# An mLSTM stage with gate quantities along the free axis and a decay logarithm summed by TensorE, in four-step groups

### Which function is being tuned?

```python
def _mlstm_head(q, k, v, ig, fg, eps=1e-06):
    s, dh = q.shape
    log_f = jax.nn.log_sigmoid(fg)
    cs = jnp.concatenate([jnp.zeros((1, 1)), jnp.cumsum(log_f, axis=0)], axis=0)
    log_d = jnp.where(jnp.tri(s, dtype=bool), (cs - cs.T)[1:, 1:] + ig.T, neg)
    m = jnp.max(log_d, axis=-1, keepdims=True)
    d = jnp.exp(log_d - m)
    c = q @ (k.T / jnp.sqrt(dh)) * d
    n = jnp.maximum(jnp.sum(c, axis=-1, keepdims=True), jnp.exp(-m))
    return c / (n + eps) @ v
...
gate_in = jnp.concatenate((q, k, v), axis=-1)
ig = (gate_in @ igate_kernel + igate_bias).swapaxes(-1, -2)[..., None]
fg = (gate_in @ fgate_kernel + fgate_bias).swapaxes(-1, -2)[..., None]
...
var = jnp.mean(jnp.square(h), axis=-1, keepdims=True)
h = (h * jax.lax.rsqrt(var + 1e-06)) * (1.0 + rms_scale)
```

### What does the change do?

- Gate logits are made with the gate columns on partitions and the tokens on the free axis: the gate weights, each of 8 columns copied into rows of a 32-row block per tile, are the stationary side and the 128 tokens of a tile the moving side (16 products of 128x128 in place of 8 products of 128x8).
- The logarithm of the forget gate (four ScalarE activations and one VectorE addition), its cumulative sum, the key term and the running maximum are now 128 x 128 arrays on VectorE and ScalarE (two scans for a group); the TensorE products with the triangular matrix and those of the turned rows are gone. The row maximum is turned once, by one transposition.
- The decay logarithm is a TensorE sum of the key part and the query part, each split into a rounded and a low part, and the mask, for each tile with 32 contracted rows; ScalarE reads it from PSUM. VectorE's addition of the key term is gone, and its spread operand is 128 x 256 once in place of 128 x 512 twice.
- A group takes four steps instead of three, the order of parts on every engine is new, and the last steps are interleaved with the first six steps of the causal attention instead of four.

```diff
         def gates(g):
+            if g == 0:
+                pe.wait_ge(t["s_made"], t["made"])
             pe.wait_ge(s_qT, g + 1)
             pe.wait_ge(s_ctxT[g % NB], loaded(g))
-            for j in range(GT):
-                at = slice(j * P, (j + 1) * P)
-                pe.matmul(ps_gate[:, j, :], qT[:, g % 2, at], t["gate_q"], start=True, stop=False,
-                          skip_group_check=True)
-                mm = pe.matmul(ps_gate[:, j, :], ctxT[:, g % NB, at], t["gate_kv"][:], start=False, stop=True,
-                               skip_group_check=True)
+            for n, x in ((0, qT[:, g % 2, :]), (1, ctxT[:, g % NB, :])):
+                for out, gate in ((ps_igate, 0), (ps_fgate, 1)):
+                    for j in range(GT):
+                        mm = pe.matmul(out[j * ROWS:(j + 1) * ROWS, :], gate_w[:, n, gate, :], x[:, j * P:(j + 1) * P],
+                                       start=(n == 0 and gate == 0), stop=(n == 1), skip_group_check=True)
             mm.then_inc(s_gate, 1)
 
-        def sums(g):
-            pe.wait_ge(s_logf, g + 1)
+        def turn_m(g):
+            pe.wait_ge(s_m, g + 1)
             if g == 0:
                 pe.wait_ge(w["q"], N)
                 pe.wait_ge(w["prods"], 2 * N)
             wait(pe, s_floor, g)
-            pe.matmul(ps_small[:, C0:C0 + 2 * GH].rearrange("p (n x) -> p n x", n=2), c("tri"),
-                      logf[:, 0:GH].unsqueeze(1).broadcast_to([P, 2, GH]), start=True, stop=True,
-                      skip_group_check=True)
-            for n in range(4):
-                s = n % 2
-                out = ps_small[heads(n), U0:U0 + SEQ]
-                pe.matmul(out, igate[rows(s), :], c("ident")[rows(s), rows(s)], start=False, stop=False,
-                          skip_group_check=True)
-                mm = pe.matmul(out, logf[rows(s), :], c("tri")[rows(s), rows(s)], start=False, stop=True,
-                               skip_group_check=True)
-            mm.then_inc(s_uT, 1)
-
-        def negm(g):
-            pe.wait_ge(s_u, g + 1)
-            pe.wait_ge(s_scan, g + 1)
-            for s in range(2):
-                mm = pe.matmul(ps_small[rows(s), M0:M0 + GH], umaxT[heads(s), :], c("pick")[heads(s), :],
-                               start=False, stop=True, skip_group_check=True)
-            mm.then_inc(s_neg, 1)
-
-        def decay_logs(g, b):
-            pe.wait_ge(s_spread, 2 * g + b + 1)
+            pe.transpose(ps_m, m[:], c("ident")).then_inc(s_mT, 1)
+
+        by_head = ps_decay.rearrange("p b (h j t) -> p b h j t", h=MH, t=SEQ)
+
+        def decay_logs(g):
+            pe.wait_ge(s_keys, g + 1)
+            pe.wait_ge(s_spread, g + 1)
             if g == 0:
                 pe.wait_ge(w["v"], N)
                 pe.wait_ge(w["k"], N)
-            wait(pe, s_dlog, 2 * g + b - 1)
-            pe.matmul(ps_decay[b], t["ident16"][:], t["keyquery16"][:], start=True, stop=False,
-                      skip_group_check=True)
-            pe.matmul(ps_decay[b], t["seqrow_r"][:], spread[:, 8 * b:8 * b + 8, :], start=False, stop=True,
-                      skip_group_check=True).then_inc(s_mbc, 1)
+            wait(pe, s_decay, 2 * g)
+            for first in range(2):
+                for b in range(2):
+                    j = 2 * b + first
+                    mm = pe.matmul(by_head[:, b, :, first, :], keys[heads(j), :], spread[heads(j), :, :],
+                                   start=(first == 0), stop=(first == 1), skip_group_check=True)
+                for b in range(2) if first == 0 else ():
+                    pe.matmul(ps_decay[:, b, :], eye16[rows(b), :, :], t["keyquery16"][rows(b), :, :], start=False,
+                              stop=False, skip_group_check=True).then_inc(s_masked, 1)
+                if first == 0:
+                    pe.wait_ge(s_masked, 2 * (g + 1))
+            mm.then_inc(s_dlog, 1)
 
         def scores(g):
...
         def step(i, parts):
-            if 1 in parts and live(i, 1, N):
-                decay_logs(i - 1, 0)
-            if 1 in parts and live(i, 0, N):
+            if 0 in parts and live(i, 1, N):
+                gates(i - 1)
+            if 1 in parts and live(i, 2, N):
+                output(i - 2)
+            if 2 in parts and live(i, 0, N):
                 turn(i)
-            if 1 in parts and live(i, 1, N):
-                negm(i - 1)
-                decay_logs(i - 1, 1)
-            if 1 in parts and live(i, 0, N):
-                gates(i)
-            if 1 in parts and live(i, 1, N):
+            if 3 in parts and live(i, 1, N):
+                turn_m(i - 1)
                 scores(i - 1)
-            if 2 in parts and live(i, 0, N):
-                sums(i)
-            if 3 in parts and live(i, 1, N):
-                output(i - 1)
+                decay_logs(i - 1)
         return step
...
+        def forget_parts(g):
+            if g == 0:
+                act.wait_ge(t["s_made"], t["made"])
+            act.wait_ge(s_gate, g + 1)
+            act.activation(fabs[:], ps_fgate, ACT.Abs, bias=t["gate_bias"][:, 1:2]).then_inc(s_fabs, 1)
+            wait(act, s_logf, g)
+            act.activation(fneg[:], ps_fgate, ACT.Relu, bias=neg_bias[:], scale=-1.0).then_inc(s_fneg, 1)
+
+        def forget_log(g):
             act.wait_ge(s_fabs, g + 1)
             act.activation(fexp[:], fabs[:], ACT.Exp, scale=-1.0).then_inc(s_fexp, 1)
             act.wait_ge(s_fexp, g + 1)
-            wait(act, s_logf, g)
             act.activation(fln[:], fexp[:], ACT.Ln, bias=one).then_inc(s_fln, 1)
 
+        def other_seq(g):
+            act.wait_ge(s_umax, g + 1)
+            wait(act, s_whole, g)
+            act.activation(other[:], umax[:, SEQ:P], ACT.Identity, bias=row("key"),
+                           scale=row("second")).then_inc(s_other, 1)
+
+        def key_low_rows(g):
+            act.wait_ge(s_u, g + 1)
+            wait(act, s_keys, g)
+            for s in range(2):
+                act.activation(low[:, s * SEQ:(s + 1) * SEQ], u[:, s * SEQ:(s + 1) * SEQ], ACT.Identity,
+                               bias=row(("first", "second")[s]), scale=row("key_low")).then_inc(s_lowk, 1)
+
+        def query_low_rows(g):
+            act.wait_ge(s_whole, g + 1)
+            wait(act, s_queries, g)
+            act.activation(low[:, P:P + SEQ], umax_of, ACT.Identity, scale=row("query_low")).then_inc(s_lowq, 1)
+
         def lower_bound(g):
-            act.wait_ge(s_neg, g + 1)
-            act.activation(floor[:], ps_small[:, M0:M0 + GH], ACT.Exp).then_inc(s_floor, 1)
...
         def step(i, parts):
+            if 0 in parts and live(i, 3, N):
+                head_rms(i - 3)
+            if 0 in parts and live(i, 2, N):
+                decays(i - 2, 0)
+                decays(i - 2, 1)
             if 0 in parts and live(i, 0, N):
                 norm_rstd(act, nm, eps, i)
+            if 1 in parts and live(i, 1, N):
+                forget_parts(i - 1)
+                forget_log(i - 1)
+            if 1 in parts and live(i, 0, N):
                 input_norm(i)
-            if (0 if i == LAST else 1) in parts and live(i, 2, N):
+            if 2 in parts and live(i, 3, N):
+                norm_rstd(act, ny, eps, i - 3)
+            if 2 in parts and live(i, 1, N):
+                other_seq(i - 1)
+                key_low_rows(i - 1)
+                query_low_rows(i - 1)
+            if 2 in parts and live(i, 3, N):
+                output_norm(i - 3)
+            if 3 in parts and live(i, 2, N):
                 squares(i - 2)
-            if 1 in parts and live(i, 0, N):
+            if 3 in parts and live(i, 0, N):
                 turned(i)
-            if 1 in parts and live(i, 2, N):
-                head_rms(i - 2)
-            if 1 in parts and live(i, 1, N):
-                decays(i - 1, 0)
-                decays(i - 1, 1)
+            if 3 in parts and live(i, 1, N):
                 lower_bound(i - 1)
-            if 2 in parts and live(i, 0, N):
-                forget(i)
-            if 2 in parts and live(i, 2, N):
-                norm_rstd(act, ny, eps, i - 2)
-                output_norm(i - 2)
         return step
...
+            dve.tensor_tensor(logf[:], fneg[:], fln[:], ALU.add).then_inc(s_logf, 1)
+            dve.wait_ge(s_logf, g + 1)
+            dve.tensor_tensor_scan(total[:], c("carry"), logf[:], 0.0, ALU.mult, ALU.add).then_inc(s_total, 1)
...
+            dve.scalar_tensor_tensor(out=u, in0=ps_igate, scalar=t["gate_bias"][:, 0:1], in1=total[:], op0=ALU.add,
+                                     op1=ALU.add).then_inc(s_u, 1)
+            dve.wait_ge(s_u, g + 1)
+            wait(dve, s_other, g)
+            dve.tensor_tensor_scan(umax[:], c("seqstart"), u, 0.0, ALU.add, ALU.max).then_inc(s_umax, 1)
+
+        def largest(g):
+            dve.wait_ge(s_umax, g + 1)
+            wait(dve, s_mT, g)
+            dve.tensor_tensor(m[:], umax[:], total[:], ALU.subtract).then_inc(s_m, 1)
...
```

(143 more changed lines are left out.)

177 lines of the change are left out of this document (68 added, 109 removed).

### Where does the old version spend its time?

The page is one execution under the profiler, slowest core; times in us unless marked ns, Lnnn a source line. Parts: engine busy times, 40 slices in busy tenths (PEclk is TensorE's granted clock), DMA queues, the critical chain, the costliest instruction groups (busy, mean ns, idle before and its releaser), DMA issues.

```text
span 823.6 us, 23876 instructions
## 1 busy us (share of the span) xinstructions
PE 756.5 (92%) x8912; PEld 585.1 (71%) x8920; DVE 665.2 (81%) x1488; ACT 494.1 (60%) x1156; POOL 550.9 (67%) x586
## 2 busy tenths in 40 slices
PE   4899767999878999999997999999999999987996
PEld 1455456888756878887886788768788888865885
DVE  3798635777677999999996689699999999986894
ACT  4665213666547777777775443467777777764442
POOL 3688633433477888888886247388888888874350
PEclk9999755555588999999999699999999999998999
DMA  9300001121100000000000000000000000000101
GB/s 293 59 1 1 0 1 24 44 40 28 57 1 2 2 3 2 2 3 3 2 3 2 2 1 1 1 2 2 3 2 3 3 2 4 2 3 1 38 28 39
DMA packets 27840, 14.59 MB, mean 18 GB/s; under 512 B 17792, under 2 KB 25088, under 8 KB 27728
## 3 DMA queue, kind: packets, MB, share of 16 engines
q1 hardware_dynamic: 27056, 12.32, 5.6%
q10 hardware_dynamic: 672, 0.76, 0.3%
HBM read 10.97 MB, written 2.10 MB: 16 GB/s over the span
## 4 chain that ended last, share of the span: by engine, by line
POOL 34%; issue 21%; PE 19%; DVE 7%; ACT 3%; POOLq 1%; DVEq 0%; ACTq 0%
POOL c_rot L1293 12%; POOL c_rsum L1303 11%; POOL c_pnorm L1284 8%; PE ps L1396 5%; PE ps L1371 3%; PE ps L690 3%; PE ps L1373 2%; PE ps L1372 2%; POOL c_ssc L1278 2%; POOL X L941 1%; DVE yn_stats L131 1%; PE ps L1413 1%; PE ps L1405 1%; DVE f_h L1475 1%; POOLq L69 1%
## 5 line engine op out<-in xcount | busy, mean ns | idle before, releaser
L1303 POOL TENSOR_TENSOR c_rsum<-c_rcos,c_rsin 128x512 f32<-128x512 f32 x128 | 161.0, 1280 | 15.3 <-DVE c_rsin L1209 15.3
L1293 POOL TENSOR_TENSOR c_rot<-c_rsum,c_inv 128x512 f32<-128x512 f32 x128 | 130.8, 1043 | 8.8 <-ACT c_inv L1163 5.3
L1208 DVE TENSOR_TENSOR c_rcos<-ps,c_costab 128x512 f32<-128x512 f32 x128 | 87.8, 686 | 32.8 <-ACT c_sq L1138 32.3
L1284 POOL TENSOR_TENSOR c_pnorm<-c_prob,c_sinv 128x512 f32<-128x512 f32 x64 | 66.7, 1042 | 40.7 <-DVE c_sinv L1248 40.7
L1029 PE MATMUL ps<-wqkv_hi,c_x_hi 128*128 128x512 f32 x192 | 88.5, 461 | 3.7 <-DVE c_x_lo L1235 3.4
L1138 ACT ACTIVATE c_sq<-ps 128x512 f32<-128x512 f32 x128 | 75.3, 589 | 20.9 <-PE ps L1031 18.8
L1209 DVE TENSOR_TENSOR c_rsin<-ps,c_sintab 128x512 f32<-128x512 f32 x128 | 86.9, 679 | 0.0
L1144 ACT ACTIVATE c_qkT<-ps 128x512 f32<-128x512 f32 x128 | 76.2, 595 | 4.0 <-PE ps L1115 3.9
L1030 PE MATMUL ps<-wqkv_lo,c_x_hi 128*128 128x512 f32 x192 | 77.4, 403 | 0.0
L1240 DVE TENSOR_REDUCE c_ss<-c_sq 128x16 f32<-128x1024 f32 x64 | 77.3, 1208 | 0.0
L1031 PE MATMUL ps<-wqkv_hi,c_x_lo 128*128 128x512 f32 x192 | 77.1, 401 | 0.0
(11 more groups left out here) (189 smaller groups left out, 1931.1 us busy)
## 6 DMA issues: line engine op xcount, KB each, us to landing
b_ctxT<-in_ctxT SPq DMA_DIRECT2D x8, 256.0 KB, 3.3
ctxpad<-in_ctx SPq DMA_DIRECT2D x32, 64.0 KB, 2.7
out<-Y SPq DMA_DIRECT2D x8, 256.0 KB, 2.3
wqkv<-in_wqkv SPq DMA_DIRECT2D x2, 768.0 KB, 8.0
w<-in_w SPq DMA_DIRECT2D x2, 341.0 KB, 5.6
X<-in_x SPq DMA_DIRECT2D x2, 256.0 KB, 4.8
X<-in_x SPq DMA_DIRECT2D x1, 512.0 KB, 8.2
lwo<-in_lwo SPq DMA_DIRECT2D x2, 256.0 KB, 6.1
```

The lines of the kernel that those rows point to most:

```text
L1208: dve.tensor_tensor(rcos[:, heads], qk[:, heads], costab[:, heads], ALU.mult).then_inc(s_rcos, 1)
L1284: pool.tensor_tensor(pnorm[:], prob[:, g % 2], sinv[:].unsqueeze(2).broadcast_to([P, LH, SEQ]), ALU.mult).then_inc(s_pn, 1)
L1293: pool.tensor_tensor(rot[:, heads], rsum[:, heads], inv[:, heads].unsqueeze(2).broadcast_to([P, LH, LHD]), ALU.mult).then_inc(s_rot, 1)
L1303: pool.tensor_tensor(rsum[:, heads], rcos[:, heads], rsin[:, heads], ALU.add).then_inc(s_rsum, 1)
```

### How fast was the old version?

| | before |
|---|---|
| time, median of 3 runs (lowest to highest) | 826.49 us (824.76 to 828.44) |
| profiled execution: its own time, its span | 825.61 us, 823.6 us |
| TensorE, VectorE, ScalarE, GpSimd busy in the span | 92%, 81%, 60%, 67% |
| busy TensorE in the stretch 60 to 80 us / 120 to 130 us / 150 to 210 us / 260 to 300 us | 19.96 of 20 / 2.62 of 10 / 59.19 of 60 / 40.00 of 40 us |
| granted TensorE clock in the same stretches | 1.00 / 0.50 / 0.50 / 1.00 |
| products of the turned maxima (8 groups), first and last start | 131.2 us and 218.0 us |

### What was expected?

The prediction took the mLSTM to be bound by TensorE at half clock, then by a loop of 10.5 to 11 us a group; 12 to 16 us saved, less about 4 us for the fourth step, gave 816 us, range 800 to 833 us.

### What happened to the run time?

Run time went down by 2.7%.

| | before | after |
|---|---|---|
| time, median of 4 runs each | 827.41 us | 804.07 us |
| ratio after to before, 95% interval | | 0.9728 (0.9683 to 0.9772) |
| span of the profiled execution | 823.6 us | 800.2 us |
| mean granted TensorE clock over the span | 0.898 | 0.914 |
| decay weights of group 0, first start | 135.65 us | 123.39 us |

The kernel is 23.3 us faster. The starts are read from the timelines, each of one profiled execution; single executions of the kernel before took 822 to 832 us, so a difference of 2 or 3 us between two starts means little, and one of 12 us is clear. They place the gain: 12.3 us are there when the first group's weights begin, the next six steps add 10.2 us (76.37 less 66.13), and from the first rotary sum of the causal attention, 22.0 us earlier, to the last one 1.9 us more are won.

A forecast was written before the change was run, and what follows sets the result against it.

The forecast's parts named there:

- TensorE at half clock bounds the stage: mLSTM stage: TensorE taken as the limit, 59.19 of 60 us busy at a granted clock of 0.50.
- The gate products shrink from 4.3 to about 2 us a group: mLSTM gate products on TensorE: 4.3 us a group before, estimated 2 us after, because products on small blocks overlap.
- TensorE would need 8 us a group, VectorE 9 to 9.5, ScalarE near 10: Work per mLSTM group after the change: TensorE about 8 us, VectorE 9 to 9.5 us, ScalarE near 10 us.
- A loop of gates, four activations, the VectorE chain and the decay products: New limit of an mLSTM group: 10.5 to 11 us, saving 1.5 to 2 us in each of 8 groups, 12 to 16 us.
- The fourth step costs about 4 us at the start and the seam: mLSTM start and seam with the causal attention: the added pipeline step was to cost about 4 us.
- Strongest way to the slow side: Gate products do not overlap, a group takes 13 us, longer seam adds 6 us: about 837 us; slower by over 0.5%: 0.20.

### Why the time came out inside the range, and why the gain was twice the forecast

The prediction was 816 us (800 to 833) from 826 us; measured were 804.07 us against 827.41 us, ratio 0.9728 (0.9683 to 0.9772). Direction and range hold; the gain is 23 us where about 10 were forecast. It has two parts of about the same size: 10.2 us in the steady stretch, from the first group's weights to the seventh's, and 12.3 us at the start, before the first group's weights. The forecast had the first part nearly right and the second with the wrong sign; that the time still fell inside is due to the width of the range.

The main cause that the runs show is one of order and arithmetic together: a finished group's tail no longer stands ahead of the next group's decay weights, and TensorE has 2.9 us less work a group, so that a group takes 11.00 us instead of 12.75 us.

**The shorter group.** In the kernel before, an mLSTM group was held at 12.7 us by two limits of equal length. One is a round of waits through output products, head norm, residual, second norm statistics, the next group's gate logarithms and the decay weights, because VectorE had them in this order (12.70 us in the chain of waits). The other goes through TensorE's output, decay, turning and gate products and the gate logarithms (also 12.70 us, seen once the first was taken out). The change shortens both to 11.0 us a group: the four-step order takes residual and second norm out of the first, the new arithmetic takes 2.9 us of TensorE's work off the second.

Either of the two alone brings little. Order without arithmetic: with the second norm a step later in the kernel before it took 829.79 us, 0.5% more, a group 12.58 us, with TensorE busy for 57.66 of 60 us. Arithmetic without order: with the second norm's statistics put back ahead of the decay weights in the changed kernel it took 818.03 us, 14 us more than the changed kernel's 804.07 us, and a group 13.07 us although TensorE was busy for only 45.04 of 60 us. Two pieces of work left out of the kernel before point the same way: half the gate products (2.1 us of TensorE a group) gave 823.92 us, 0.4% less, a group still 12.66 us; VectorE's addition of the key term (10.9 us busy in all) gave 826.65 us and a group of 12.74 us. The new four-step order with the old arithmetic was not tried as a whole. That its groups would stay above 12 us is an estimate, from the TensorE work of a group in two kernels with the old arithmetic: 12.6 us (59.19 of 60 us at 12.75 us a group) and 12.1 us (57.66 of 60 us at 12.58 us).

**The start.** The first group's decay weights start at 123.39 us instead of 135.65 us. The changed kernel and the three kernels made from it have them at 123.1 to 125.7 us, the kernel before and the six made from it at 133.5 to 139.2 us, so this part does not hang on what a group costs afterwards: the changed kernel with the statistics put back has the weights at 125.17 us and is 1.0% faster than before although its groups are longer. The new arithmetic and the new order are both in those four, and no run parts them here.

Most of it, 11.1 us, is there when the windowed attention ends: its last residual starts at 116.28 us instead of 127.35 us. Before, the turning and gate products of group 0 stood on TensorE from 103.91 to 109.2 us ahead of the windowed attention's next products; the four-step order puts the gates a step later, and those products start at 102.75 us instead of 109.17 us. And GpSimd's last three additions for the windowed attention began at 121.12 us, behind the shift of group 1's norm (120.97 us), while in the changed kernel they were done at 113.0 us, ahead of it. A small share is clock: TensorE's granted clock was 0.60 and 0.67 in the stretches 100 to 110 and 110 to 120 us of the changed kernel and 0.50 in both before. The remaining 1.2 us lie between residual and weights (8.3 us before, 7.1 us after). But an earlier residual is not enough by itself. With only the first parts of group 0 moved behind the windowed attention's last steps, in the kernel before, the residual came 7.9 us earlier and the weights 2.1 us (133.58 us), because group 0's own gate logarithm then followed the residual and its scores still stood behind the next group's turning and gate products; the kernel took 824.12 us, 3 us less. Which change gives the 12 us was read from the traces and not tried by itself, so this half of the gain is placed and its cause is not shown.

The steps of the prediction, one by one:

- *TensorE at half clock bounds the stage (59.19 of 60 us busy).* Half right. It was one of two equal limits, and its busy share alone could not tell: the row showed 98.7%, but relief of 2.1 us a group moved the group by 0.1 us.
- *The gate products shrink from 4.3 to about 2 us a group since small blocks overlap.* The overlap and the 2 us are right: 1.9 us a group in the timeline. Their 128 records of 421 ns, 54 us if they ran one by one, are 8.7 us busy. The Trainium skill, page "TensorEngine Tiling (Array Packing)", section "When to Use Tiling", says that a stationary side with a free dimension of 32 allows four column tiles; the trace agrees with an overlap of that kind. The 4.3 us are wrong: they add two rows that overlap in time, and in the timeline the old gate products take 3.4 us, so the saving is 1.5 us and not 2.3.
- *TensorE would need 8 us a group, VectorE 9 to 9.5, ScalarE near 10.* From the busy times of 60 us at 11.0 us a group they need 9.7, 10.0 and 9.2 us. TensorE went from 12.6 to 9.7 us, 2.9 us less: 1.5 us of gate products, 1.2 us of sums and turned rows, 0.2 us of decay products.
- *A loop of gates, four activations, the VectorE chain and the decay products sets the new length, 10.5 to 11 us.* Right: one such round is 10.85 us in the chain and the mean is 11.00 us. A saving of 1.75 us a group is in the forecast 1.5 to 2. Times 8 groups it was to give 12 to 16 us; from the first group's weights to the last's there are seven steps, and they gave 9.6 us (88.5 less 78.9).
- *The fourth step costs about 4 us at the start and the seam.* This is the step that failed. The start gave back 12.3 us, and the seam cost nothing (4.5 us from the last group's weights to the first rotary sum, 4.6 us before). The term came from the depth of the pipeline and not from what the first group waits for. With this term at its measured size, 10 us of steady gain and 12 us of start give 22 us, close to the measured 23 us. Had the start cost 4 us as forecast, this steady gain would have left about 6 us.
- *Strongest way to the slow side: the gate products do not overlap, 837 us.* They overlap, so this did not come.

### What carries over to other kernels?

An engine that is 98% busy can be one of two limits of equal length: walk the chain of waits through one full period, and look for the round that returns to the same instruction, before pricing relief for the busiest engine. In a software pipeline with fixed orders, ask of each part what stands ahead of it that belongs to another group: where a long tail of a finished group stands ahead of the next group's work, moving it and cheaper arithmetic can each be worth nothing alone and 1.75 us a group together. Price the start by itself too: look at what the first group's parts stand behind, and at what they hold up, in the phase ahead (12 us here, more than the steady stretch gave). Moving one part by itself can close a new round on another engine: the second norm's statistics alone, moved later in the kernel before, made it 13.5 us slower, statistics, deviation and application moved together 4.6 us.

### What did the runs show of the hardware?

- A VectorE operation with both tensor inputs in SBUF was stretched by a GpSimd operation beside it: the query part (128x64) took 0.28 us alone and 1.23 us next to GpSimd's 1.27 us product, ending within 0.1 us of it (164.04 and 163.95 us). With that product cut to one column per head the kernel took 800.56 us instead of 804.07 us. The Trainium skill, page "Trainium Architecture — The Big Picture", section "What this means for kernel authors", calls the port pair shared by VectorE and GpSimd "an exclusive lock (not a bandwidth split)"; the trace agrees. The decay weights, which read PSUM and SBUF, kept their 1.29 us for two beside GpSimd's residual addition (started at 134.51 and 134.39 us).
- TensorE's granted clock stayed at 0.50, its 1.2 GHz level, in the steady stretch of both kernels, with TensorE busy 59.19 and 52.77 of 60 us.
